# Second layer's product with W3: three rounded-float32 products of 128 columns each in place of one in float32

## The chip, the cores and the metric

One core of a Trainium2 chip runs the whole program. The metric is the device time of one execution in microseconds (us). TensorE multiplies matrices, ScalarE and VectorE empty its results out of PSUM, GpSimd does small work on the side, and DMA queues move data.

## The reference, cut to what matters

Four graph layers follow each other over 8 graphs of 1024 nodes with 128 features. Each adds its result to its input and normalises the rows. The change lies in the second one:

```python
def _L1_gnn_ref(x, adj, S, W1, W2, W3):          # called with adj twice: adj * S = adj * adj
    def _slconv(x, adj, S, W):
        support = jnp.einsum('bnf,fh->bnh', x, W)
        return jnp.einsum('nm,bmh->bnh', adj * S, support)
    h = jax.nn.relu(_slconv(x, adj, S, W1))      # W1: 128 x 256
    h = jax.nn.relu(_slconv(h, adj, S, W2))      # W2: 256 x 512
    return _slconv(h, adj, S, W3)                # W3: 512 x 128
```

## The kernel before

The second layer is the function `layer1`. It runs four trips over pairs of graphs (g = 0, 1); trips 1 to 3 are one hardware loop on ScalarE and VectorE, all four are one on TensorE. A trip is a list of 48 jobs. Each job fills one of the 8 PSUM banks (128 partitions by 512 columns of float32) and is emptied by ScalarE ("a"), by VectorE ("d") or by both ("ad"). The order of the work is that list: every engine goes through it in program order and waits by counters (`filled` for what TensorE has filled, `act_out` and `dve_out` for what has been emptied). On TensorE `free(job)` waits until the job 8 places back in the list has been emptied, and `emptied(job)` waits for an operand.

The jobs of a trip, in order, are `y1` (adjacency times x), `h1` (times W1, relu), `y2` (adjacency times h1), `h2` (times W2, relu), `s3` (times W3), `z` (adjacency times s3) and `o` (turn back to node rows, add, normalise). n counts the halves of 512 nodes. The tail of the `h2` and `s3` part stands as `h2(0,0)`, `h2(1,0)`, `s3(0,0)`, `h2(0,1)`, `s3(1,0)`, `h2(1,1)`, `s3(0,1)`, `s3(1,1)`, each written (g,n); an `h2` is four jobs of one bank each (q = 0 to 3), an `s3` is one.

Nearly all products of this layer are in "rounded float32" (fp32r). A value v is kept as hi (v rounded to fp32r, written by ScalarE) and lo (v - hi, written by VectorE in `low` or `low_relu`, which wait for ScalarE's copy). A product is then hi*hi + hi*lo + lo*hi. The product with W3 is the exception: `h2t` (relu of h2, one copy) and `w3` are plain float32, and an `s3` job is 16 matmuls (4 node tiles t by 4 quarters q of the 512 features). Each has a block of `h2t` of 128 by 128 as its stationary operand and 128 columns of `w3` as its moving one. In the trace a float32 matmul leaves two records for one instruction, an fp32r matmul one, so an `s3` job shows 32 records.

`zt` is the buffer that ScalarE fills in the `z` jobs. Before the first trip it also takes the loaded W1 and W2 (`w1_f`, `w2_f`), which `split_weights` on VectorE splits. In the last trip `split_scaled` on VectorE prepares the third layer's first input: it scales graph 0 into `xs`, which lies in `zt`, and splits it into `l2.x_hi` and `l2.x_lo`. ScalarE's first `z` job waits for that in the last trip. In the other trips `split_x` prepares the next two graphs at the same place of the list, ahead of `s3(0,1)`.

Of the kernel before, what the change touches and what calls it, by code (L numbers as in the profile page):

```python
# [18 lines left out]
F32R = mybir.dt.float32r  # L19
BF16 = mybir.dt.bfloat16  # L20
ALU = mybir.AluOpType
# [3 lines left out]
P = 128  # L25
# [563 lines left out]
def split_weights(nc, dve, pairs, sem):  # L589

    for n, (w, hi, lo) in enumerate(pairs):
        nc.vector.tensor_copy(hi, w).then_inc(sem, 1)
        dve.wait_ge(sem, 2 * n + 1)
        nc.vector.tensor_tensor(lo, w, as_f32(hi), ALU.subtract).then_inc(sem, 1)


def layer1(nc, W1, W2, W3, after, l2, keep):
# [12 lines left out]
        jobs += [(("y2", g, c, n), "ad") for n in range(HALVES) for c in range(B1)]  # L610

    def h2_jobs(g, n):
        return [(("h2", g, n, q), "a" if q % 2 == 0 else "d") for q in range(B2)]

    def s3_job(g, n):
        return [(("s3", g, n), "ad")]
# [9 lines left out]

    with ExitStack() as ctx:
        m = Mem(nc, ctx, "l1")
        zt = m.sb("zt", [P, G, HALVES, BANK])
        zt_flat = zt[:].rearrange("p g n c -> p (g n c)")  # L630
        w2_f, w1_f, xs = zt_flat[:, 0:B1 * H2], zt_flat[:, B1 * H2:B1 * H2 + H1], zt_flat[:, 0:BC]
        w1_hi, w1_lo = m.sb("w1_hi", [P, H1], F32R), m.sb("w1_lo", [P, H1], F32R)
        w2_hi, w2_lo = m.sb("w2_hi", [P, B1 * H2], F32R), m.sb("w2_lo", [P, B1 * H2], F32R)
        w3 = m.sb("w3", [P, B2, C])

        n_hi, n_lo = [keep.n_hi, m.sb("n_hi1", [P, NT * H1], F32R)], [keep.n_lo, m.sb("n_lo1", [P, NT * H1], F32R)]
        f_hi, f_lo = ([m.sb(f"f_{k}{g}", [P, B1 * N], F32R) for g in range(G)] for k in ("hi", "lo"))
        h2t = [m.sb(f"h2t{g}", [P, B2, BANK]) for g in range(G)]
        scratch = m.sb("scratch", [P, 2, P])
        edge, edge_inv, diag, dpart, deg, expo = (m.sb(n, [P, NT]) for n in ("edge", "edge_inv", "diag", "dpart", "deg", "expo"))  # L640
        y = m.sb("y", [P, 2, NT // 2, C])
# [10 lines left out]
        def bank(job):  # L652
            return ps[order.bank(job)]
# [7 lines left out]
        @block.sync  # L661
        def _(sp):
            sp.dma_start(w1_f, W1).then_inc(s["w_in"], 16)
            sp.dma_start(w2_f.rearrange("p (k h) -> p k h", h=H2), W2.rearrange("(k p) h -> p k h", p=P)).then_inc(s["w_in"], 16)
            sp.dma_start(w3[:], W3.rearrange("(k p) h -> p k h", p=P)).then_inc(s["w_in"], 16)
            n1, n2, p1, p2, w_qkv = after
            sp.dma_start(l2.w1_in[:], n1.rearrange("(k p) d -> p k d", p=P)).then_inc(s["next_in"], 16)
            sp.dma_start(l2.w2_in[:], n2).then_inc(s["next_in"], 16)
            for i, v in enumerate(p1):
                for k in range(l2.KH):  # L670
                    sp.dma_start(l2.p1[:, i, k:k + 1], v[k * P:(k + 1) * P].rearrange("(p o) -> p o", o=1)).then_inc(s["p_in"], 16)
            for k, v in enumerate(p2):
                sp.dma_start(l2.p2[:, k:k + 1], v.rearrange("(p o) -> p o", o=1)).then_inc(s["p_in"], 16)
            sp.dma_start(keep.w_qkv[:], w_qkv).then_inc(s["p_in"], 16)
            sp.wait_ge(s["p_in"], 16 * (3 * l2.KH + 4))

        @block.tensor
        def _(pe):
            pe.wait_ge(act_out, ap)
            pe.wait_ge(dve_out, dp)  # L680
            with pe.Fori(0, NB // G) as r:
# [37 lines left out]
                def s3(g, n):  # L719
                    job = ("s3", g, n)  # L720
                    free(job)
                    emptied(("h2", g, n, B2 - 2))
                    emptied(("h2", g, n, B2 - 1))
                    for t in range(4):
                        for q in range(B2):
                            last = nc.tensor.matmul(bank(job)[:, t * P:(t + 1) * P], h2t[g][:, q, t * P:(t + 1) * P], w3[:, q, :],
                                                    start=q == 0, stop=q == B2 - 1)
                    last.then_inc(filled, 1)

                for g in range(G):  # L730
                    pe.wait_ge(s["x_lo"], r * G + g + 1)
                    for n in range(HALVES):
                        over_nodes(("y1", g, n), g, BC, n)
                pe.wait_ge(s["w_split"], 4)
                for g in range(G):
                    for n in range(NT // 2):
                        job = ("h1", g, n)
# [52 lines left out]
        @block.scalar  # L790
        def _(act):

            for t in range(NT):
                if t >= 4:
                    act.wait_ge(s["rows"], t - 3)
                nc.scalar.activation(h2t[t % 4 // 2][:, t % 2 * 2:t % 2 * 2 + 2, :].rearrange("p q n -> p (q n)"), keep.neg_a[:, t, :],
                                     ACT.Copy, accum_out=keep.rows[:, t:t + 1]).then_inc(s["rows"], 1)
            act.wait_ge(s["rows"], NT)
            def copy_adjacency(mt):

                act.wait_ge(s["adj_ps"], mt + 1)
                nc.scalar.activation(keep.a2t[:, mt, :], turned(mt), ACT.Copy, scale=-1.0).then_inc(s["adj_act"], 1)

            def trip(r, last):
                def out(dst, job, func=ACT.Copy):
                    act.wait_ge(filled, r * pp + order.count("p", job))
                    nc.scalar.activation(dst, bank(job)[:], func).then_inc(act_out, 1)  # L807

                for job, by in order.jobs:
                    if "a" not in by:  # L810
                        continue
                    kind, g, n = job[0], job[1], job[-1]
                    if kind == "y1":
                        out(f_hi[g][:, n * BANK:(n + 1) * BANK], job)
                    elif kind == "h1":
                        out(n_hi[g][:, n * BANK:(n + 1) * BANK], job, ACT.Relu)
                    elif kind == "y2":
                        at = job[2] * N + n * BANK
                        out(f_hi[g][:, at:at + BANK], job)
                    elif kind == "h2":  # L820
                        out(h2t[g][:, n, :], job, ACT.Relu)
                    elif kind == "s3":
                        out(n_hi[g][:, n * BANK:(n + 1) * BANK], job)
                    elif kind == "z":
                        if last and (g, n) == (0, 0):
                            act.wait_ge(s["x2_lo"], 1)
                        out(zt[:, g, n, :], job)
                if last:
                    for mt in (0, 1, 2):
                        copy_adjacency(mt)  # L830
                for g in range(G):
                    for n in range(HALVES):
                        x_half = keep.x_all[:, bass.ds((r * G + g) * BC + n * BANK, BANK)].rearrange("p (t c) -> p t c", c=C)
                        norm.scalar(nc, act, y[:, n], x_half, (r * G + g) * HALVES + n, n)
                        if last and (g, n) != (1, 1):
                            copy_adjacency(4 + 2 * g + n)

            with act.Fori(0, TRIPS - 1) as r:
                trip(r, False)
            trip(TRIPS - 1, True)  # L840
# [35 lines left out]
        def _(dve):  # L876
# [42 lines left out]
            def trip(r, last):  # L919
# [11 lines left out]
                for job, by in order.jobs:  # L931
                    if job == ("s3", 0, 1) and not last:
                        for g in range(G):
                            split_x((r + 1) * G + g, g)
                    if job == ("s3", 0, 1) and last:
                        split_scaled()
                    if "d" not in by:
                        continue
# [2 lines left out]
                    if kind == "y1":  # L941
                        low(f_lo[g][:, part], f_hi[g][:, part], job)
                    elif kind == "h1":
                        low_relu(n_lo[g][:, part], n_hi[g][:, part], job)
                    elif kind == "y2":
                        at = job[2] * N + n * BANK
                        low(f_lo[g][:, at:at + BANK], f_hi[g][:, at:at + BANK], job)
                    elif kind == "h2":
                        dve.wait_ge(filled, r * pp + order.count("p", job))
                        nc.vector.tensor_scalar(h2t[g][:, n, :], bank(job)[:], 0.0, None, ALU.max).then_inc(dve_out, 1)  # L950
                    elif kind == "s3":
                        low(n_lo[g][:, part], n_hi[g][:, part], job)
                    elif kind == "o":
                        x_half = keep.x_all[:, bass.ds((r * G + g) * BC + n * BANK, BANK)]
                        dve.wait_ge(filled, r * pp + order.count("p", job))
                        group = (r * G + g) * HALVES + n
                        norm.wait_slot(dve, group)
                        nc.vector.tensor_tensor(y[:, n].rearrange("p t c -> p (t c)"), bank(job)[:], x_half, ALU.add).then_inc(dve_out, 1)
                        dve.wait_ge(dve_out, (r + 1) * dp + order.count("d", job))
                        norm.vector(nc, dve, y[:, n], group, n)  # L960
# [4 lines left out]
                dve.sem_inc(s[name], 1)  # L965
            split_x(1, 1)
            dve.wait_ge(s["w_in"], 48)
            split_weights(nc, dve, ((w1_f, w1_hi[:], w1_lo[:]), (w2_f, w2_hi[:], w2_lo[:])), s["w_split"])
            with dve.Fori(0, TRIPS - 1) as r:
                trip(r, False)  # L970
            dve.wait_ge(s["rows"], NT)
# [759 lines left out]
```

## Time and profile before

| what | value |
|---|---|
| time, median of 3 runs | 1518.44 us (1518.4 to 1518.57) |
| profiled execution, own time | 1518.86 us |
| profiled execution, span from first to last instruction | 1517.1 us |
| TensorE busy | 1415.6 us, 93% of the span |
| VectorE busy | 1031.8 us, 68% |
| ScalarE busy | 918.0 us, 61% |
| mean granted TensorE clock | 0.966 of full speed |
| second layer on TensorE | from about 331 us to about 743 us of the span |

The profile names engines PE (TensorE matmul), PEld (TensorE weight load), DVE (VectorE), ACT (ScalarE), POOL (GpSimd) and SP. Durations of matmuls overlap, since they are pipelined: what one costs in a row of many is the distance between starts, not its duration. Line numbers (L726) are those of the kernel before.

### The profile page before, as it was taken

What the parts mean: (1) busy time and instruction counts of PE and PEld (TensorE: products, weight loads), DVE (VectorE), ACT (ScalarE), POOL (GpSimd) and SP (SyncE); (2) the same over time, 40 slices, a digit from 0 to 9 for tenths busy, and PEclk for the clock granted to TensorE, in tenths of its full rate; (3) what the DMA queues carried; (4) which work ended last, traced back from release to release, by engine and by line L of the source; (5) the groups of instructions that cost most, each with busy time, mean ns of one, the idle gap of its engine ahead of it and who ended that gap; (6) DMA issues with size and microseconds to landing.
All of it is one profiled execution on the core that took longest, in us unless ns stands there. A gap on an engine that the chain in (4) does not pass through costs nothing. (4 is left out here: it accounts for less than half of the span.)

```text
span 1517.1 us, 27724 instructions
## 1 busy us (share of the span) xinstructions
PE 1415.6 (93%) x9364; PEld 1098.7 (72%) x9364; DVE 1031.8 (68%) x2085; ACT 918.0 (61%) x1673; POOL 276.6 (18%) x416
## 2 busy tenths in 40 slices
PE   5999999979999999999799843999999999999997
PEld 4888888868888888888688332666666666666665
DVE  5988888943332242342477663888888898888897
ACT  3666666762141141231323655989988898889896
POOL 2234444320010010010370032011111111111112
PEclk8999999999999999999899965999999999999999
DMA  7000000010000000000000003353333425151510
GB/s 225 1 1 1 0 0 0 0 38 1 1 1 0 0 0 0 0 0 0 0 1 0 0 0 69 94 124 83 99 101 87 119 64 144 41 147 36 146 40 15
DMA packets 39950, 63.73 MB, mean 42 GB/s; under 512 B 4896, under 2 KB 22688, under 8 KB 39840
## 3 DMA queue, kind: packets, MB, share of 16 engines
q1 hardware_dynamic: 39456, 61.56, 15.5%
q8 instruction: 59, 0.97, 0.3%
q10 hardware_dynamic: 384, 0.79, 0.2%
q14 instruction: 51, 0.42, 0.1%
HBM read 39.26 MB, written 18.87 MB: 38 GB/s over the span
## 5 line engine op out<-in xcount | busy, mean ns | idle before, releaser
L1630 DVE CUSTOM_DVE_ANT_0 l_e_s<-l_pS,keep_neg_a 128x1024 f32<-128x1024 f32 x256 | 311.9, 1218 | 32.0 <-PE l_pS L1506 28.4
L1578 ACT ACTIVATE l_e_s<-l_e_s,l_rmin 128x1024 f32<-128x1024 f32 x256 | 296.2, 1157 | 19.9 <-DVE l_rmin L1630 14.7
L1489 PEld LDWEIGHTS l_pE<-keep_ident,l_e_s 128*128 128x128 f32 x2048 | 221.7, 141 | 96.2 <-issue 85.9
L1489 PE MATMUL l_pE<-keep_ident,l_e_s 128*128 128x128 f32 x2048 | 279.7, 280 | 7.1 <-issue 4.3
L1506 PE MATMUL l_pS<-l_k,l_q 128*128 128x512 f32 x512 | 193.8, 460 | 8.2 <-DMA l_q<-l_lo_s 8.2
L1586 ACT COPY l_et<-l_pE 128x512 f32<-128x512 f32 x256 | 148.8, 581 | 31.8 <-PE l_pE L1489 29.7
L1639 DVE COPY l_et<-l_pE 128x512 f32<-128x512 f32 x192 | 132.0, 688 | 15.7 <-PE l_pE L1489 15.1
L1520 PE MATMUL l_pV<-l_et,l_v_n 128*32 128x256 f32 x2048 | 136.9, 385 | 0.0
L109 POOL TENSOR_TENSOR l_ln_ve<-l_ln_mv,l_ln_consts 128x2 f32<-128x2 f32 x64 | 12.8, 200 | 674.7 <-DVE l_ln_mv L96 674.7
L408 ACT ACTIVATE l_e_s<-l_e_s,l_rmin 128x1024 f32<-128x1024 f32 x64 | 73.8, 1153 | 83.1 <-DVE l_rmin L525 82.9
L347 PE MATMUL l_pV<-l_et,l_h_n 128*128 128x256 f32 x512 | 121.0, 379 | 1.4 <-DVE l_y L539 1.3
L347 PEld LDWEIGHTS l_pV<-l_et,l_h_n 128*128 128x128 f32 x512 | 96.5, 189 | 17.0 <-issue 2.1
L924 DVE TENSOR_TENSOR l_f_lo<-l_ps,l_f_hi 128x512 fp32r<-128x512 f32 x48 | 32.6, 690 | 111.7 <-ACT l_f_hi L807 111.7
L704 PE MATMUL l_ps<-graph_a2t,first_n_hi 128*128 128x512 f32 x256 | 101.4, 396 | 4.8 <-DVEq L965 4.8
L704 PE MATMUL l_ps<-graph_a2t,first_n_lo 128*128 128x512 f32 x256 | 100.6, 393 | 0.0
L704 PE MATMUL l_ps<-graph_a2t,l_n_lo 128*128 128x512 f32 x256 | 99.6, 389 | 0.0
L704 PE MATMUL l_ps<-graph_a2t,l_n_hi 128*128 128x512 f32 x256 | 99.6, 389 | 0.0
L1520 PEld LDWEIGHTS l_pV<-l_et,l_v_n 128*32 128x32 f32 x2048 | 53.9, 109 | 62.6 <-issue 37.3
L1506 PEld LDWEIGHTS l_pS<-l_k,l_q 128*128 128x128 f32 x512 | 80.8, 194 | 22.6 <-issue 17.5
L807 ACT ACTIVATE l_f_hi<-l_ps 128x512 fp32r<-128x512 f32 x48 | 28.0, 595 | 105.6 <-PE l_ps L704 105.4
L513 DVE TENSOR_TENSOR l_t_s<-l_pS,keep_neg_a 128x1024 f32<-128x1024 f32 x64 | 78.1, 1220 | 19.9 <-PE l_pS L334 19.8
L525 DVE CUSTOM_DVE_ANT_0 l_e_s<-l_e_s,l_t_s 128x1024 f32<-128x1024 f32 x64 | 79.7, 1245 | 0.2 <-DVE l_e_s L520 0.2
(239 smaller groups left out, 2727.2 us busy)
## 6 DMA issues: line engine op xcount, KB each, us to landing
l_k<-k_stage SPq DMA_DIRECT2D x28, 512.0 KB, 8.2
l_q<-q_stage SPq DMA_DIRECT2D x56, 256.0 KB, 5.0
keep_x_all<-in_x SPq DMA_DIRECT2D x8, 512.0 KB, 7.1
l_a_f<-in_adj SPq DMA_DIRECT2D x8, 512.0 KB, 9.8
out_x<-l_y SPq DMA_DIRECT2D x32, 128.0 KB, 1.9
k_stage<-l_hi_s SPq DMA_DIRECT2D x7, 512.0 KB, 2.7
k_stage<-l_lo_s SPq DMA_DIRECT2D x7, 512.0 KB, 3.6
q_stage<-l_hi_s SPq DMA_DIRECT2D x7, 512.0 KB, 2.7
```

The lines of the kernel that those rows point to most:

```text
L347: last = nc.tensor.matmul(pV[:, 0, :], h_n[par][:, j, :], et[ib % 2][:, j, :], start=j == 0, stop=j == NT - 1)
L408: nc.scalar.activation(e_s[:, st % 4, :], e_s[:, st % 4, :], ACT.Exp, bias=rmin[:, st:st + 1], scale=-1.0, accum_out=rsum[:, st:st + 1]).t ...
L513: nc.vector.tensor_tensor(t_s[:, st % 4, :], pS[st % 2][:].rearrange("p a b -> p (a b)"), keep.neg_a[:, st, :], ALU.mult).then_inc(s["t_do ...
L525: nc.vector.tensor_tensor_reduce(out=e_s[:, st % 4, :], in0=e_s[:, st % 4, :], in1=t_s[:, st % 4, :], scale=1.0, scalar=3e38, op0=ALU.add, ...
L704: last = nc.tensor.matmul(bank(job)[:], v[:, at:at + P], keep.a2t[:, t, n * BANK:(n + 1) * BANK], start=t == 0 and k == 0, stop=t == NT - ...
L1489: last = nc.tensor.transpose(pE[k][:, j * P:(j + 1) * P], e_s[:, st % 4, (4 * k + j) * P:(4 * k + j + 1) * P], keep.ident[:])
L1506: last = nc.tensor.matmul(pS[st % 2][:, k, :], q4[:, h, at:at + P], k4[par][:, h, k * BANK:(k + 1) * BANK], start=True, stop=True)
L1520: last = nc.tensor.matmul(pV[h * HD:(h + 1) * HD, :], v_n[par][:, j, h * HD:(h + 1) * HD], et[ib % 2][:, h, j, :], start=j == 0, stop=j == ...
L1578: nc.scalar.activation(e_s[:, st % 4, :], e_s[:, st % 4, :], ACT.Exp, bias=rmin[:, st:st + 1], scale=-1.0, accum_out=rsum[:, st // 8, st % ...
L1586: nc.scalar.copy(et[ib % 2][:, h, 0:4, i2 * P:(i2 + 1) * P], pE[0][:].rearrange("p (j i) -> p j i", i=P))\
L1630: nc.vector.tensor_tensor_reduce(out=e_s[:, st % 4, :], in0=pS[st % 2][:].rearrange("p a b -> p (a b)"), in1=keep.neg_a[:, 2 * ib + i2, :] ...
L1639: nc.vector.tensor_copy(et[ib % 2][:, h, 4:8, i2 * P:(i2 + 1) * P], pE[1][:].rearrange("p (j i) -> p j i", i=P))\
```

## The change

The activations after W2 are kept as hi and lo as everywhere else in the layer, and W3 is split as W1 and W2 are. An `s3` job becomes 48 fp32r matmuls of 128 moving columns in place of 16 float32 ones. Both engines empty every `h2` job: ScalarE writes hi, VectorE lo.

No new large buffer is made. The lo of graph g = 0 lies on `zt`, that of g = 1 on `l2.x_hi` and `l2.x_lo`. For that reason `split_scaled` moves behind both last `s3` jobs, and the loaded W3 goes through `zt` too.

```diff
     def h2_jobs(g, n):
-        return [(("h2", g, n, q), "a" if q % 2 == 0 else "d") for q in range(B2)]
+        return [(("h2", g, n, q), "ad") for q in range(B2)]
...
+        zt_at = -(-nc.sbuf_base // 32) * 32
         zt = m.sb("zt", [P, G, HALVES, BANK])
         zt_flat = zt[:].rearrange("p g n c -> p (g n c)")
+        w3_f = zt_flat[:, B1 * H2 + H1:B1 * H2 + H1 + B2 * C]
...
-        w3 = m.sb("w3", [P, B2, C])
+        w3_hi, w3_lo = m.sb("w3_hi", [P, B2 * C], F32R), m.sb("w3_lo", [P, B2 * C], F32R)
...
-        h2t = [m.sb(f"h2t{g}", [P, B2, BANK]) for g in range(G)]
+        h2_hi = [m.sb(f"h2_hi{g}", [P, B2, BANK], F32R) for g in range(G)]
+        h2_lo0 = nc.alloc_sbuf_tensor_at("l1_h2_lo0", [P, B2, BANK], F32R, offset=zt_at)
+
+        def h2_lo(g, q):
+            return h2_lo0[:, q, :] if g == 0 else (l2.x_hi, l2.x_lo)[q // 2][:, q % 2 * BANK:(q % 2 + 1) * BANK]
...
                         for q in range(B2):
-                            last = nc.tensor.matmul(bank(job)[:, t * P:(t + 1) * P], h2t[g][:, q, t * P:(t + 1) * P], w3[:, q, :],
-                                                    start=q == 0, stop=q == B2 - 1)
+                            hi, lo, w = h2_hi[g][:, q, t * P:(t + 1) * P], h2_lo(g, q)[:, t * P:(t + 1) * P], slice(q * C, (q + 1) * C)
+                            for k, (v, w3) in enumerate(((hi, w3_hi), (hi, w3_lo), (lo, w3_hi))):
+                                last = nc.tensor.matmul(bank(job)[:, t * P:(t + 1) * P], v, w3[:, w],
+                                                        start=q == 0 and k == 0, stop=q == B2 - 1 and k == 2)
...
-                pe.wait_ge(s["w_split"], 4)
+                pe.wait_ge(s["w_split"], 6)
...
-                        out(h2t[g][:, n, :], job, ACT.Relu)
+                        out(h2_hi[g][:, n, :], job, ACT.Relu)
...
-                    if job == ("s3", 0, 1) and last:
+                    if job == ("z", 0, 0) and last:
                         split_scaled()
...
-                        dve.wait_ge(filled, r * pp + order.count("p", job))
-                        nc.vector.tensor_scalar(h2t[g][:, n, :], bank(job)[:], 0.0, None, ALU.max).then_inc(dve_out, 1)
+                        low_relu(h2_lo(g, n), h2_hi[g][:, n, :], job)
...
-            split_weights(nc, dve, ((w1_f, w1_hi[:], w1_lo[:]), (w2_f, w2_hi[:], w2_lo[:])), s["w_split"])
+            split_weights(nc, dve, ((w1_f, w1_hi[:], w1_lo[:]), (w2_f, w2_hi[:], w2_lo[:]), (w3_f, w3_hi[:], w3_lo[:])), s["w_split"])
```

The first place is on TensorE, inside the loop over trips: the end of `h2(1,0)`, the job `s3(0,0)` and the start of `h2(0,1)`. `l_w_hi` and `l_w_lo` are the weights W2 at L714 and W3 at L735, `l_f_hi` and `l_f_lo` the values after `y2`. Before:

```order
L714 MATMUL l_ps<-l_f_hi,l_w_lo 128x512
L688 REGISTER_ALU x2
L726 MATMUL l_ps<-l_w,l_h2t 128x128 x16
L714 MATMUL l_ps<-l_f_hi,l_w_hi 128x512
L714 MATMUL l_ps<-l_f_lo,l_w_hi 128x512
```

The same place in the changed kernel, where `l_h_hi` is the new high part and `l_h_lo_2755` the low part that lies on `zt`:

```order
L721 MATMUL l_ps<-l_f_hi,l_w_lo 128x512
L693 REGISTER_ALU x3
L735 MATMUL l_ps<-l_w_hi,l_h_hi 128x128
L735 MATMUL l_ps<-l_w_lo,l_h_hi 128x128
L735 MATMUL l_ps<-l_w_hi,l_h_lo_2755 128x128
L735 MATMUL l_ps<-l_w_hi,l_h_hi 128x128
```

The three rows of L735 repeat 16 times for a job: 48 matmuls stand where 16 stood.

The second place is on VectorE in the last trip, from the four jobs of `h2(1,1)` to the first `o` job. Before:

```order
L924 TENSOR_TENSOR l_n_lo<-l_ps,l_n_hi 128x512
L950 TENSOR_SCALAR l_h2t<-l_ps 128x512 x2
L907 TENSOR_TENSOR l_zt<-keep_x_all,l_dinv 128x1024
L910 CAST l_x_hi<-l_zt 128x1024
L912 TENSOR_TENSOR l_x_lo<-l_zt,l_x_hi 128x1024
L924 TENSOR_TENSOR first_n_lo<-l_ps,first_n_hi 128x512
L924 TENSOR_TENSOR l_n_lo<-l_ps,l_n_hi 128x512
L958 TENSOR_TENSOR l_y<-l_ps,keep_x_all 128x512
```

In the changed kernel, where the low parts of `h2(1,1)` go to `l_x_hi` and `l_x_lo`:

```order
L933 TENSOR_TENSOR l_n_lo<-l_ps,l_n_hi 128x512
L937 SCALAR_TENSOR_TENSOR l_x_hi<-l_ps,l_h_hi 128x512 x2
L937 SCALAR_TENSOR_TENSOR l_x_lo<-l_ps,l_h_hi 128x512 x2
L933 TENSOR_TENSOR first_n_lo<-l_ps,first_n_hi 128x512
L933 TENSOR_TENSOR l_n_lo<-l_ps,l_n_hi 128x512
L916 TENSOR_TENSOR l_zt<-keep_x_all,l_dinv 128x1024
L919 CAST l_x_hi<-l_zt 128x1024
L921 TENSOR_TENSOR l_x_lo<-l_zt,l_x_hi 128x1024
```

VectorE has four instructions for the jobs where it had two, and the three of `split_scaled` (L907 to L912, now L916 to L921) stand behind those of the two last `s3` jobs.

## Rows read from the trace of the kernel before

**Rows 1.** The page: busy time, share of the span and instructions by engine.

```profile
PE 1415.6 (93%) x9364; PEld 1098.7 (72%) x9364; DVE 1031.8 (68%) x2085; ACT 918.0 (61%) x1673; POOL 276.6 (18%) x416
```

**Rows 2.** Windows: from:to, length, busy of PE, PEld, DVE, ACT, POOL (records), clock, DMA.

```profile
348.00:743.00 395.00, 394.27 (x2151) 341.21 (x2150) 129.86 (x288) 105.50 (x192) 22.21 (x55) 1.00 0.00 0
402.40:405.89 3.49, 3.49 (x34) 3.49 (x32) 0.69 (x1) 0.00 (x0) 0.00 (x0) 1.00 0.00 0
```

**Rows 3.** Waits of TensorE: us in total, times, longest.

```profile
PE l_ps L704 <- DVEq L965: 4.8, 1, 4.8
```

**Rows 4.** TensorE in order of time: start, us, record; one lone `s3`, then two together.

```profile
402.40 3.73 PE L726 MATMUL l_ps<-l_w,l_h2t 128*128 128x128 f32 x32
405.89 0.48 PE L714 MATMUL l_ps<-l_f_hi,l_w_hi 128*128 128x512 f32 x1
406.20 0.40 PE L714 MATMUL l_ps<-l_f_lo,l_w_hi 128*128 128x512 f32 x1
...
716.46 7.30 PE L726 MATMUL l_ps<-l_w,l_h2t 128*128 128x128 f32 x64
723.52 0.48 PE L704 MATMUL l_ps<-graph_a2t,first_n_hi 128*128 128x512 f32 x1
723.83 0.40 PE L704 MATMUL l_ps<-graph_a2t,first_n_lo 128*128 128x512 f32 x1
```

**Rows 5.** TensorE in order of time: fp32r of 256, float32 turns, fp32r of 512.

```profile
347.70 0.28 PE L742 MATMUL l_ps<-l_w_hi,l_f_hi 128*128 128x256 f32 x1
...
350.93 0.28 PE L742 MATMUL l_ps<-l_w_hi,l_f_hi 128*128 128x256 f32 x1
...
433.10 1.91 PE L770 MATMUL l_ps<-keep_ident,l_zt 128*128 128x128 f32 x16
...
687.52 0.39 PE L714 MATMUL l_ps<-l_f_hi,l_w_hi 128*128 128x512 f32 x1
...
698.18 0.39 PE L714 MATMUL l_ps<-l_f_hi,l_w_lo 128*128 128x512 f32 x1
```

**Rows 6.** Weight loads by line and form: busy us, mean ns, idle before.

```profile
L726 PEld LDWEIGHTS l_ps<-l_w,l_h2t 128*128 128x128 f32 x512 | 59.0, 192 | 0.9
L1520 PEld LDWEIGHTS l_pV<-l_et,l_v_n 128*32 128x32 f32 x2048 | 53.9, 109 | 62.6 <-issue 37.3 <-ACT l_et L1586 2.7
L742 PEld LDWEIGHTS l_ps<-l_w_hi,l_f_lo 128*128 128x128 f32 x64 | 12.3, 192 | 0.0
L770 PEld LDWEIGHTS l_ps<-keep_ident,l_zt 128*128 128x128 f32 x64 | 7.2, 140 | 0.5
```

**Rows 7.** VectorE in order of time around `s3(0,1)` of the first trip.

```profile
411.62 0.69 DVE L950 TENSOR_SCALAR l_h2t<-l_ps 128x512 f32<-128x512 f32 x1 [2.03 <-PE l_ps L714]
412.23 0.68 DVE L880 CAST first_n_hi<-keep_x_all 128x1024 fp32r x1
...
414.81 1.23 DVE L882 TENSOR_TENSOR l_n_lo<-keep_x_all,l_n_hi 128x1024 fp32r<-128x1024 f32 x1
415.96 0.68 DVE L924 TENSOR_TENSOR first_n_lo<-l_ps,first_n_hi 128x512 fp32r<-128x512 f32 x1
```

**Rows 8.** VectorE in order of time at the layer's start.

```profile
337.41 0.69 DVE L592 CAST l_w_hi<-l_zt 128x1024 fp32r<-128x1024 f32 x1
338.13 1.23 DVE L594 TENSOR_TENSOR l_w_lo<-l_zt,l_w_hi 128x1024 fp32r<-128x1024 f32 x1
340.17 0.69 DVE L924 TENSOR_TENSOR l_f_lo<-l_ps,l_f_hi 128x512 fp32r<-128x512 f32 x1 [0.81 <-ACT l_f_hi L807]
```

**Rows 9.** VectorE, ScalarE and TensorE in order of time in the last trip.

```profile
717.26 1.22 DVE L907 TENSOR_TENSOR l_zt<-keep_x_all,l_dinv 128x1024 f32<-128x1024 f32 x1
...
719.25 1.22 DVE L912 TENSOR_TENSOR l_x_lo<-l_zt,l_x_hi 128x1024 fp32r<-128x1024 f32 x1
...
727.51 0.60 ACT L807 ACTIVATE l_zt<-l_ps 128x512 f32<-128x512 f32 x1 [3.11 <-PE l_ps L704]
...
738.13 1.91 PE L770 MATMUL l_ps<-keep_ident,l_zt 128*128 128x128 f32 x16
```

More of the change, by code:

```diff
@@ L664, in _ @@
             sp.dma_start(w2_f.rearrange("p (k h) -> p k h", h=H2), W2.rearrange("(k p) h -> p k h", p=P)).then_inc(s["w_in"], 16)
-            sp.dma_start(w3[:], W3.rearrange("(k p) h -> p k h", p=P)).then_inc(s["w_in"], 16)
+            sp.dma_start(w3_f.rearrange("p (k h) -> p k h", h=C), W3.rearrange("(k p) h -> p k h", p=P)).then_inc(s["w_in"], 16)
             n1, n2, p1, p2, w_qkv = after
@@ L795, in _ @@
                     act.wait_ge(s["rows"], t - 3)
-                nc.scalar.activation(h2t[t % 4 // 2][:, t % 2 * 2:t % 2 * 2 + 2, :].rearrange("p q n -> p (q n)"), keep.neg_a[:, t, :],
+                nc.scalar.activation(h2_hi[t % 4 // 2][:, t % 2 * 2:t % 2 * 2 + 2, :].rearrange("p q n -> p (q n)"), keep.neg_a[:, t, :],
                                      ACT.Copy, accum_out=keep.rows[:, t:t + 1]).then_inc(s["rows"], 1)
```

## The prediction

> **What bounds the kernel now.** I read the page first: TensorE is busy for 1415.6 of 1517.1 us, the others far less [rows 1]. That is an average over four layers, so I cut out the second layer with windows. From 348 to 743 us TensorE is busy for 394.27 of 395.00 us at full clock (1.00), VectorE for 129.86 and ScalarE for 105.50 us [rows 2]. The list of TensorE's waits has one entry for this layer that matters, 4.8 us ahead of its first matmul, while the input is split [rows 3]. So the second layer lasts as long as TensorE's stream of matmuls. A matmul added there costs its full distance to the next, and work of a few us for VectorE or ScalarE costs nothing as long as it is ready before TensorE asks.
>
> Next I read what the product with W3 takes. A lone `s3` job starts at 402.40 and the next job at 405.89: 3.49 us for 32 records. The second matmul of that next job comes 0.31 us behind the first (405.89 to 406.20), where two fp32r matmuls of 512 columns otherwise lie 0.2268 us apart: (698.18 - 687.52) / 47 [rows 4, 5]. The first fp32r matmul behind a float32 job thus comes with a surcharge of about 0.08 us, which goes away with the float32 job. Counted from the job's start to that second matmul, less one normal distance, a lone job costs 3.80 - 0.227 = 3.573 us. The pair at the end of the trip costs 723.83 - 716.46 - 0.227 = 7.143 us. A trip has two lone jobs and one pair: 14.29 us, four trips 57.2 us. **That is all that the change takes away on the path: 57.2 us.**
>
> **What it adds on TensorE.** 16 `s3` jobs of 48 matmuls are 768 pairs of weight load and matmul. Each has its own stationary block of 128 by 128 and only 128 moving columns. No row shows an fp32r matmul of 128 columns, so its distance is bounded from its neighbours.
>
> - From below, by the columns. At 512 columns the distance is 0.2268 us, at 256 it is (350.93 - 347.70) / 27 = 0.1196 us [rows 5]. The 256 columns between them cost 0.1072 us, 0.419 ns each. Carried on to 128 columns this gives 0.1196 - 0.0536 = 0.066 us, if nothing but the columns counts.
> - From above, if a matmul of fewer columns costs no more than one of 256: 0.1196 us.
> - By the weight load. A float32 `s3` job has a load of the same block of four-byte values ahead of each record, and its records lie 3.49 / 32 = 0.109 us apart [rows 4]. A load of 128 columns lasts 192 ns in the records for float32 and fp32r alike, a load of 32 columns 109 ns [rows 6]: 83 ns for 96 columns, 0.86 ns each, so 0.111 us for 128 columns, if the rest of the record is a fixed part that overlaps. At 256 moving columns such a load hides behind the columns, at 128 it can't.
>
> The load is what I take to bind: a pair costs between 0.1092 (float32's pace for a load) and 0.1196 us (the distance at 256 columns, where fp32r has some 13 ns beyond its columns that may come on top of a load too). I take the middle, 0.1144 us, since nothing tells these two apart. 768 x 0.1144 = 87.9 us. The ends are 83.9 and 91.9 us.
>
> The Trainium skill has a rule against this change: "TensorE: Matmul & The Clock Gate", section "LDWEIGHTS (loading the stationary operand)", puts a load at its columns over 1.2 GHz, and the section on weight-path modes says that the fast load is not used for FP32. By that rule, as an estimate, a pair of 128 columns would take 107 ns and the 768 pairs 82 us, 25 us more than the float32 jobs. The load records of this case, 0.86 ns for a column, agree.
>
> **What it adds elsewhere, and what hides it.**
>
> - *Emptying `h2`.* An `h2` job is six matmuls, 6 x 0.2268 = 1.36 us on TensorE. ScalarE now needs 0.60 us for each (the copy of the same size in [rows 9]) and VectorE 0.69 us [rows 7], where each did every other one. Both keep pace. The low part is there 0.7 us later than the single copy was, but each `s3` job has a whole other job of at least 3 us between it and its operands. Cost 0. Without that cover it would be at most 0.7 us for each of 16 jobs, 11 us.
> - *`split_x` ahead of `s3(0,1)`.* It begins at 412.23 and the low part of `s3(0,1)` ends at 416.64; the `z` jobs that need it begin on TensorE after both last `s3` jobs, some 7 us behind 411.4 (the pair takes 7.06 us) [rows 4, 7]. With the extra low part VectorE comes about 0.7 us later, TensorE about 4 us later. Cost 0.
> - *`split_scaled` moved.* In the last trip it takes from 717.26 to 720.47, 3.2 us [rows 9]. It now starts after the last low part of `s3`, so ScalarE's first `z` copy comes at most 5 us behind TensorE instead of directly. Its reader is `o(0,0)`, which in the trace starts at 738.13, 10.6 us after that copy at 727.51 [rows 9], and ScalarE has 0.60 us of work in each 3.6 us. Cost 0; without the cover up to 3.2 us, once.
> - *W3's split at the start.* A cast and a subtraction of 512 columns: the cast at most 0.69 us (that of 1024 columns), the subtraction 0.69 us. They follow 339.36 and end by 340.8, and push VectorE's first low part of `y1` (340.17) by 0.6 us. TensorE asks for it and for the weights at `h1`, at 347.70 [rows 5, 8]. Cost 0.
>
> **The sum.** 87.9 - 57.2 = +30.7 us. The profiled execution took 1518.86 us by its own time, 1.8 us more than its span, and lies 0.42 us above the median of the runs shown; none of that changes with the edit. 1518.4 + 30.7 = **1549.1 us**, 2.0% slower. With the two ends of the pair's cost it is 1545.1 to 1553.1.
>
> **The rivals.** The price of a pair decides all. The break-even lies at 57.2 / 768 = 0.0745 us.
>
> *The load hides and only the columns count, so it gets faster.* At 0.066 us the 768 pairs take 50.7 us, 6.5 us less. `split_x` would then be late by some 0.1 us in three trips: about 1512.3 us, 0.4% faster. For it: loads do run under matmuls here, and the records of the turns show loads of 140 ns at the same block size [rows 6], so a load may be shorter than I take it for. Against it: the fp32r load shows 192 ns, like float32's. This is the rival on the other side, and it decides from 0.0745 us down. Chance 0.09, with 0.02 of no change beside it.
>
> *The load is hidden in part.* Halfway between 0.066 and 0.109, at 0.088 us, the pairs take 67.3 us: +10, 1528.5 us. The Trainium skill ("TensorE: Matmul & The Clock Gate", section "Back-to-back issue gap") has a stream of pairs at N = 128 sustain about 81 ns each; by that page, as an estimate, the sum would be +5 us. No row of this trace shows such a distance for a four-byte block. Chance 0.04.
>
> *Load and columns do not overlap.* 0.111 + 0.066 = 0.177 us, 135.9 us in all: +79, 1597 us. Against it: at 256 columns the same sum would be 0.231 us, and the row says 0.1196. Chance 0.05.
>
> *With few columns fp32r runs at float32's pace.* Then each of the three products costs what the one did, 2 records of 0.109 to 0.112 us: 3 x 57.2 = 171.6 us, +114, 1632.8 us. For it: every fp32r matmul of the trace has 256 columns or more, so nothing shows that the quick way holds below that. Against it: 512 and 256 lie on one line, and an fp32r matmul of 128 columns would cost nearly twice one of 256. Chance 0.20.
>
> The forecast's own case, 0.109 to 0.120 us a pair, keeps 0.60.
>
> **How the numbers follow.** A measurement of this kernel tells changes above 0.2%, 3 us, from none. Faster: 0.09. The same (a pair of 0.0706 to 0.0784 us): 0.02. Slower: 0.89, the sum of all the others. The likeliest case alone would have 1545 to 1553. It holds only 6 in 10, so the range must take in float32's pace: up to 1634. Below it goes to 1543, the likeliest case with 2 us for the edges of the jobs. It leaves out the hidden and half-hidden load, 0.15 together.
>
> **What would show it.** In the changed profile an `s3` job should take 5.2 to 5.7 us from its first record to the next job's, with 48 records about 0.11 us apart and weight loads of about 190 ns that follow each other without a gap; the pair at the trip's end 10.5 to 11.5 us. TensorE should have no new wait in the second layer, the clock should stay at 1.00 there, and what follows the layer should be shifted and otherwise unchanged. VectorE should have 32 more instructions for `h2` and two for W3. Records 0.066 us apart, or twice 0.11 us apart, would show me wrong at the one price that matters. A wait of TensorE on VectorE ahead of an `s3` or a `z` would show the cover misjudged.

## The result, and the profile after

The changed kernel takes 1549.26 us (median of 4 runs, 1548.93 to 1549.84), the kernel before 1518.51 us on the same chip (4 runs, 1518.40 to 1519.53). That is 30.75 us more, a ratio of 1.0193 with a 95% interval from 1.0180 to 1.0206. Forecast were 1549.1 us and +30.7 us.

The profiled execution took 1549.84 us by its own time and 1547.7 us by its span, where the span before was 1517.1 us. Busy time, share of the span and instructions by engine, from the page of the changed kernel:

```profile
PE 1443.1 (93%) x9620; PEld 1125.5 (73%) x9620; DVE 1055.5 (68%) x2119; ACT 936.9 (61%) x1705; POOL 276.2 (18%) x416
```

Against [rows 1], TensorE has 256 records more: 768 for `s3` where 512 stood. VectorE has 34 instructions more, 32 for `h2` and two for W3, and ScalarE 32 more. TensorE's busy time grew by 27.5 us, close to the whole loss.

Windows of the changed kernel: the second layer, the double `s3` job at the end of the first trip and that of the last (from:to, length, busy of PE, PEld, DVE, ACT and POOL with their records, granted clock, DMA share, GB/s).

```profile
348.00:774.00 426.00, 424.84 (x2426) 371.24 (x2425) 153.52 (x320) 125.94 (x227) 23.15 (x56) 1.00 0.00 0
415.75:426.42 10.67, 10.67 (x97) 10.66 (x96) 5.21 (x7) 1.19 (x2) 0.00 (x0) 1.00 0.01 2
742.58:753.25 10.67, 10.67 (x97) 10.67 (x96) 1.54 (x3) 1.19 (x2) 0.00 (x0) 1.00 0.00 0
```

In the second and third row the busy times of PE and PEld agree to 0.01 us: the records of the weight loads leave no gap in all 10.67 us, and the clock is at its upper level. In the layer as a whole TensorE stands still for 1.2 us of 426, where it was 0.7 of 395 [rows 2].

TensorE in order of time (start, us, record), a lone `s3` job of the first trip, the double job of the last, and the first turn of the last trip (that row is cut off where the view ends; only its start is used):

```profile
404.92 0.22 PE L735 MATMUL l_ps<-l_w_hi,l_h_hi 128*128 128x128 f32 x1
404.97 0.28 PE L735 MATMUL l_ps<-l_w_lo,l_h_hi 128*128 128x128 f32 x1
405.08 0.27 PE L735 MATMUL l_ps<-l_w_hi,l_x_hi 128*128 128x128 f32 x1
405.20 0.27 PE L735 MATMUL l_ps<-l_w_hi,l_h_hi 128*128 128x128 f32 x1
...
410.11 0.28 PE L735 MATMUL l_ps<-l_w_hi,l_x_lo 128*128 128x128 f32 x1
410.22 0.45 PE L721 MATMUL l_ps<-l_f_hi,l_w_hi 128*128 128x512 f32 x1
410.51 0.39 PE L721 MATMUL l_ps<-l_f_lo,l_w_hi 128*128 128x512 f32 x1
...
742.58 0.22 PE L735 MATMUL l_ps<-l_w_hi,l_h_hi 128*128 128x128 f32 x1
742.64 0.28 PE L735 MATMUL l_ps<-l_w_lo,l_h_hi 128*128 128x128 f32 x1
...
753.14 0.28 PE L735 MATMUL l_ps<-l_w_hi,l_x_lo 128*128 128x128 f32 x1
753.25 0.45 PE L711 MATMUL l_ps<-graph_a2t,first_n_hi 128*128 128x512 f32 x1
753.54 0.39 PE L711 MATMUL l_ps<-graph_a2t,first_n_lo 128*128 128x512 f32 x1
...
767.85 1.36 PE L779 MATMUL l_ps<-keep_ident,l_zt 128*128 128x128 f32 x11
```

Three things are to be read here, beside [rows 4].

- **The distance.** From the second matmul of the lone job to its 48th there are 46 steps: (410.11 - 404.97) / 46 = 0.1117 us. In the double job it is (753.14 - 742.64) / 94 = 0.1117 us. That is the price of a pair.
- **The first step of a job is shorter.** The second matmul comes 0.05 to 0.06 us behind the first (404.92 to 404.97, 742.58 to 742.64). With half the moving columns (`half_columns` below) it comes 0.03 us behind (404.03 to 404.06), so this step goes with the columns. That the loads of both had run under the 512-column matmul ahead of them is the likely reason, but it is not shown.
- **The surcharge stays.** The second 512-column matmul behind the job comes 0.29 us after the first (410.22 to 410.51, 753.25 to 753.54), not 0.227. It was 0.31 behind a float32 job.

A lone job takes 410.22 - 404.92 = 5.30 us instead of 3.49, a double one 10.67 instead of 7.06. Counted as in the prediction (to the second matmul behind it, less 0.227) they are 5.36 and 10.73 us. A trip has two of the first and one of the second, 21.46 us, and four trips 85.8 us where there were 57.2.

One weight load of the new form, and the waits of TensorE in this layer, in two views (load: busy us, mean ns, idle ahead; wait: us, times, longest):

```profile
L735 PEld LDWEIGHTS l_ps<-l_w_hi,l_h_hi 128*128 128x128 f32 x256 | 49.1, 192 | 0.5
```

```profile
PE l_ps L711 <- DVEq L973: 4.8, 1, 4.8
```

The load lasts 192 ns in its record as it did in float32 [rows 6], though loads follow each other every 112 ns: their records overlap. The wait ahead of the layer's first matmul is that of [rows 3], under a new line number, and no wait was added in this layer.

### The profile page after: what moved, and what is told of

Same layout as the page of the kernel before. It is cut to its first block and busy times, and to the rows that moved or that the text cites. A ratio compares the mean times of both kernels' runs of the same rounds, so it can differ in the third digit from the quotient of the medians.

```text
span 1547.7 us, 28366 instructions
## 1 busy us (share of the span) xinstructions
PE 1443.1 (93%) x9620; PEld 1125.5 (73%) x9620; DVE 1055.5 (68%) x2119; ACT 936.9 (61%) x1705; POOL 276.2 (18%) x416
## 5 line engine op out<-in xcount | busy, mean ns | idle before, releaser
L1514 PEld LDWEIGHTS l_pS<-l_k,l_q 128*128 128x128 f32 x512 | 80.8, 194 | 22.2 <-issue 17.5
```

Source lines behind the costliest of these rows:

```text
L1514: last = nc.tensor.matmul(pS[st % 2][:, k, :], q4[:, h, at:at + P], k4[par][:, h, k * BANK:(k + 1) * BANK], start=True, stop=True)
```

## The experiments

The first four ran on one chip, beside the kernel before at 1520.22 us (19 runs there). The last two ran on another, where it took 1520.05 us (15 runs). Each edit is to the changed kernel.

**Everything but the products** (`side_only`). `s3` multiplies only the high parts, with the 16 float32 matmuls of before. The splits, the second emptying of `h2`, the moved `split_scaled` and the placement of the low parts all stay. The two products with low parts are left out.

```diff
-                            for k, (v, w3) in enumerate(((hi, w3_hi), (hi, w3_lo), (lo, w3_hi))):
-                                last = nc.tensor.matmul(bank(job)[:, t * P:(t + 1) * P], v, w3[:, w],
-                                                        start=q == 0 and k == 0, stop=q == B2 - 1 and k == 2)
+                            last = nc.tensor.matmul(bank(job)[:, t * P:(t + 1) * P], as_f32(hi), as_f32(w3_hi[:, w]),
+                                                    start=q == 0, stop=q == B2 - 1)
```

> Everything of the change but TensorE's part: both engines empty every h2 job, W3 is split, split_scaled stands late; an s3 job is again 16 float32 matmuls (of the high parts alone, so the low parts are left out of the result). Theory (all of the loss is in TensorE's pairs of load and matmul, the rest is covered): 1518.5 us, within 0.2% of the kernel before, no new wait of TensorE. Rival (part of the loss comes from the work that VectorE and ScalarE got, or from the later split_scaled): above 1521.5 us, with a wait of TensorE on VectorE ahead of an s3 or z job.

Measured: 1521.38 us, ratio 1.0013 (1.0003 to 1.0022): 2 us more, at most 3, and just clear of nothing. In TensorE's timeline a lone job stands as before:

```profile
402.00 3.73 PE L734 MATMUL l_ps<-l_w_hi,l_h_hi 128*128 128x128 f32 x32
405.48 0.48 PE L721 MATMUL l_ps<-l_f_hi,l_w_hi 128*128 128x512 f32 x1
405.80 0.40 PE L721 MATMUL l_ps<-l_f_lo,l_w_hi 128*128 128x512 f32 x1
```

From the layer's first matmul to the first turn of its last `o` job it takes 406.44 us, where the kernel before takes 406.74. From the layer's first `h1` matmul on it is 390.43 us in both (347.30 to 737.73, and 347.70 to 738.13 before). TensorE has no new wait in this layer. So all 34 new instructions of VectorE and the two moves cost nothing there, and whatever the 2 us are, they lie outside. The loss in the layer is in the matmuls.

**Two products in place of three** (`two_products`). The product of the low part of h2 is left out: 32 matmuls a job.

```diff
-                            for k, (v, w3) in enumerate(((hi, w3_hi), (hi, w3_lo), (lo, w3_hi))):
+                            for k, (v, w3) in enumerate(((hi, w3_hi), (hi, w3_lo))):
```

(and `stop` at k == 1)

> The changed kernel without lo*hi: 32 matmuls of 128 columns in an s3 job instead of 48; the third product is left out of the result. Theory (each pair costs 0.1117 us, nothing is paid once a job): 256 pairs fewer are 28.6 us fewer, 1520.7 us, about the kernel before. Rival (a price once for each job, or a wait for the low part that only the third product reads): clearly off that, as 1510 us if a wait goes with it, or 1530 us if part of the loss is paid for each job.

Measured: 1522.15 us, ratio 1.0014 (1.0004 to 1.0024): 2.1 us more than before, where 2.2 was expected. No wait went away with the third product. TensorE in order of time:

```profile
394.00 0.22 PE L735 MATMUL l_ps<-l_w_hi,l_h_hi 128*128 128x128 f32 x1
394.06 0.28 PE L735 MATMUL l_ps<-l_w_lo,l_h_hi 128*128 128x128 f32 x1
...
397.41 0.28 PE L735 MATMUL l_ps<-l_w_lo,l_h_hi 128*128 128x128 f32 x1
397.52 0.45 PE L721 MATMUL l_ps<-l_f_hi,l_w_hi 128*128 128x512 f32 x1
```

32 pairs take 3.52 us and the 32 records of 16 float32 matmuls took 3.49 [rows 4]. So a pair costs the same whether it is half of a float32 matmul or an fp32r product. The price is linear in the number of pairs: 16 more of them a job make 5.30 - 3.52 = 1.78 us, 0.111 us each.

**Half the load** (`half_load`). The stationary block keeps its 128 rows but has only 64 columns; half the nodes are left out. Matmuls and moving columns stay.

```diff
-                                last = nc.tensor.matmul(bank(job)[:, t * P:(t + 1) * P], v, w3[:, w],
+                                last = nc.tensor.matmul(bank(job)[0:64, t * P:(t + 1) * P], v[:, 0:64], w3[:, w],
```

> The changed kernel with a stationary block of 64 columns instead of 128 in each of the 48 matmuls (half of the nodes of the product with W3 is left out); the moving columns stay 128. Theory (the weight load binds): the load halves, the columns bind at 0.066 us (53 ns of columns and the 13 ns that fp32r showed beside them), 768 pairs take 50.7 us instead of 86: 1514 us. Rival (128 moving columns in fp32r have this price by themselves): unchanged at 1549 us, pairs still 0.112 us apart.

Measured: 1511.35 us, ratio 0.9944 (0.9927 to 0.9960): 8.5 us less than before, where 4.5 was expected. TensorE in order of time:

```profile
394.27 0.22 PE L735 MATMUL l_ps<-l_w_hi,l_h_hi 128*64 128x128 f32 x1
394.33 0.22 PE L735 MATMUL l_ps<-l_w_lo,l_h_hi 128*64 128x128 f32 x1
...
395.71 0.22 PE L735 MATMUL l_ps<-l_w_hi,l_h_hi 128*64 128x128 f32 x1
```

The distance falls to (395.71 - 394.33) / 23 = 0.060 us, the job to 2.88 us. That is less than the 0.066 us of the expectation, and 768 times the difference is 4.6 us, about what it missed by. The loads, by line and form, show 135 ns in their records instead of 192:

```profile
L735 PEld LDWEIGHTS l_ps<-l_w_hi,l_h_hi 128*64 128x64 f32 x256 | 34.6, 135 | 0.5
```

With 128 columns moving as before, what went away is the load. That rules out float32's pace for the columns, and it rules out load and columns one after the other, which would have left some 0.11 us. The edit also halves the rows of the result that are written. That they set the distance is ruled out by the next run, which halves the result too and leaves the distance.

**Half the columns** (`half_columns`). The load stays at 128 columns and 64 columns move; half the features are left out.

```diff
-                                last = nc.tensor.matmul(bank(job)[:, t * P:(t + 1) * P], v, w3[:, w],
+                                last = nc.tensor.matmul(bank(job)[:, t * P:t * P + 64], v, w3[:, q * C:q * C + 64],
```

> The changed kernel with 64 moving columns instead of 128 in each of the 48 matmuls (half of the features of the product with W3 is left out); the stationary block stays 128 by 128. Theory (the weight load binds): unchanged at 1549 us, pairs 0.112 us apart. Rival (the moving columns bind, at about 0.87 ns each): pairs 0.056 us apart, 43 us less: 1506 us.

Measured: 1607.38 us, ratio 1.0585 (1.0567 to 1.0602). That is 87 us above the kernel before on the same chip, where the changed kernel is 31 above it on its own: some 56 us slower with half the columns, against an expectation of no change. Two views are needed. TensorE in order of time, in a job of the first trip:

```profile
393.79 0.28 PE L735 MATMUL l_ps<-l_w_hi,l_h_hi 128*128 128x64 f32 x1
...
396.69 0.28 PE L735 MATMUL l_ps<-l_w_hi,l_h_lo 128*128 128x64 f32 x1
...
423.89 0.40 PE L735 MATMUL l_ps<-l_w_hi,l_x_hi 128*128 128x64 f32 x1
424.10 0.40 PE L735 MATMUL l_ps<-l_w_hi,l_h_hi 128*128 128x64 f32 x1
```

The first two rows are 26 steps apart: 0.1115 us each. So the columns do not matter and the load sets the distance. The last two, 27 us later in the same trip, are 0.21 us apart. The windows say why (columns as above; the seventh value is the granted clock):

```profile
404.03:409.31 5.28, 5.28 (x50) 5.28 (x48) 0.85 (x2) 0.60 (x1) 0.00 (x0) 1.00 0.01 3
409.31:412.00 2.69, 2.69 (x9) 2.15 (x9) 0.69 (x1) 0.60 (x1) 0.00 (x0) 0.55 0.00 0
416.44:419.80 3.36, 3.36 (x32) 3.35 (x31) 2.66 (x5) 0.60 (x1) 0.00 (x0) 1.00 0.00 0
419.83:433.70 13.87, 13.87 (x67) 13.87 (x67) 2.52 (x3) 0.60 (x1) 0.00 (x0) 0.50 0.00 1
433.70:441.70 8.00, 8.00 (x30) 6.49 (x31) 0.69 (x1) 1.20 (x2) 0.00 (x0) 0.80 0.00 0
```

In this trip the clock is granted at 1.00 (2.4 GHz) through both lone jobs. It falls to 0.50 (1.2 GHz) behind the second and in the midst of the double job; windows with 0.55 and 0.80 hold stretches at both levels. In the three later trips the distance goes from 0.11 to 0.21 us already within each lone job. Of the layer's 12 stretches of `s3` only the very first passes without a slow stretch in it or behind it. TensorE did not stand still before it fell: its records fill every window, with matmuls of 64 columns behind loads of 128. The double job runs at full clock for its first 3.4 us; the rest of it and the first `z` matmuls behind it, up to 437.1, run at half the pace. At 0.50 the load too comes only every 0.21 us, so its pace follows the granted clock. This run therefore confirms the load as the bound at full clock by its rows, not by its time. The changed kernel moves 128 columns at the same distance and its clock stays at 1.00.

**The parts in bfloat16** (`bf16`). High and low parts of h2 and of W3 are bfloat16, with the same 48 matmuls a job. This changes the precision of this product. The low parts of h2 get buffers of their own.

```diff
-        w3_hi, w3_lo = m.sb("w3_hi", [P, B2 * C], F32R), m.sb("w3_lo", [P, B2 * C], F32R)
+        w3_hi, w3_lo = m.sb("w3_hi", [P, B2 * C], BF16), m.sb("w3_lo", [P, B2 * C], BF16)
...
-        h2_hi = [m.sb(f"h2_hi{g}", [P, B2, BANK], F32R) for g in range(G)]
-        h2_lo0 = nc.alloc_sbuf_tensor_at("l1_h2_lo0", [P, B2, BANK], F32R, offset=zt_at)
+        h2_hi, h2_low = ([m.sb(f"h2_{k}{g}", [P, B2, BANK], BF16) for g in range(G)] for k in ("hi", "low"))
```

> The changed kernel with the high and low parts of h2 and of W3 in bfloat16 instead of fp32r: the same 48 matmuls of 128 by 128 by 128 in an s3 job, half the bytes (what the two bfloat16 parts cannot hold of a float32 value is left out). Theory (the load of a four-byte block binds, not the count of instructions): a bfloat16 block loads faster, as in the bfloat16 turns of this kernel, 0.056 us apart; 768 pairs take 43 us against 57 for the float32 product: 14 us less than the kernel before, 1505 us on a chip where that takes 1519. Rival (any load of 128 columns takes 0.11 us): as the changed kernel, 2% slower than before.

Measured: 1510.05 us, ratio 0.9933 (0.9917 to 0.9948): 10 us less than before, where 14 was expected. TensorE in order of time, and the load by line and form:

```profile
393.79 0.22 PE L734 MATMUL l_ps<-l_w_hi,l_h_hi 128*128 128x128 bf16 x1
393.85 0.22 PE L734 MATMUL l_ps<-l_w_lo,l_h_hi 128*128 128x128 bf16 x1
...
395.24 0.22 PE L734 MATMUL l_ps<-l_w_hi,l_h_low 128*128 128x128 bf16 x1
```

```profile
L734 PEld LDWEIGHTS l_ps<-l_w_lo,l_h_hi 128*128 128x128 bf16 x256 | 25.1, 98 | 0.0
```

The distance is (395.24 - 393.85) / 25 = 0.0556 us and a job takes 2.66 us, 48 pairs in less than the 32 records of float32 took. The block has the same shape and half the bytes, and its load shows 98 ns instead of 192. The number of instructions is that of the changed kernel, so it is not a price of the instruction that sets the 0.112 us there. The moving side has half the bytes too, but `half_load` reaches 0.060 us with four-byte columns. Now `z` asks before VectorE has its low part, three times and 1.1 us in all (waits: us, times, longest):

```profile
PE l_ps L710 <- DVE first_n_lo L932: 1.1, 3, 0.4
```

So the cover that cost nothing in the changed kernel is thin: with a double job of under 6 us, `split_x` shows. The layer takes 395.73 us, 11.0 less than before. The pairs cost what was expected; these waits and the surcharge behind each job had been left out.

**W3 as the stationary side** (`turned`). All three fp32r products stay, but with blocks of W3 stationary and 512 nodes moving: 12 matmuls a job. ScalarE copies the result, and four float32 turns bring it back to rows of nodes. The list of jobs is moved about so that other matmuls cover the copy: `s3(0,0)` is turned behind `h2(0,1)`, `s3(1,0)` behind `h2(1,1)`, and `s3(1,1)` behind the first `z`.

```diff
+                        for k, (v, w3) in enumerate(((hi, w3_hi), (lo, w3_hi), (hi, w3_lo))):
+                            last = nc.tensor.matmul(bank(job)[:], w3[:, w], v, start=q == 0 and k == 0, stop=q == B2 - 1 and k == 2)
...
+                        last = nc.tensor.transpose(bank(job)[:, t * P:(t + 1) * P], s3t[g][:, n, t * P:(t + 1) * P], keep.ident[:])
```

> All three products kept, in fp32r, but with W3's block stationary and 512 nodes moving: 12 matmuls of 512 columns instead of 48 of 128, then ScalarE's copy and four float32 turns bring the result back to node rows; one s3 job stands behind the first z job to cover the copy. Theory (a load hides as soon as the columns outlast it): 12 x 0.2268 + 4 x 0.109 = 3.16 us for a job against 3.57 in the kernel before, with a surcharge of 0.08 us behind each group of turns 5 to 6 us less over 16 jobs: 0.3 to 0.4% faster than the kernel before. Rival (the copies between the two steps are not covered): at least 1 us of waits of TensorE on ScalarE or VectorE in each trip, no faster than before.

Measured: 1516.25 us, ratio 0.9975 (0.9966 to 0.9984), 0.25% faster than before; 0.3 to 0.4% was expected. The turns of a job in TensorE's timeline:

```profile
401.84 0.60 PE L745 MATMUL l_ps<-keep_ident,l_s3t 128*128 128x128 f32 x4
402.20 0.48 PE L738 MATMUL l_ps<-l_h_hi,l_w_hi 128*128 128x512 f32 x1
402.51 0.40 PE L738 MATMUL l_ps<-l_x_hi,l_w_hi 128*128 128x512 f32 x1
```

The four turns take 402.20 - 401.84 = 0.36 us, the 12 matmuls 2.7 to 2.9 us (12 x 0.2268 = 2.72). The layer takes 401.79 us, 4.95 less than before, and TensorE has no new wait in it: the copies are covered. The same three products therefore cost 30 us more or 5 us less than float32, according to how many loads they need and how many columns share one. Of all versions run, bfloat16 parts are the fastest, and this is the fastest that keeps the change's precision; both beat the kernel before.

## Why the prediction was right, and where it was off

**TensorE bounds the layer, and a matmul costs its full distance.** This held, but for the first matmuls behind each change of shape. The layer grew from 406.74 us (first matmul 331.39, last `o` 738.13) to 436.67 us (331.18 to 767.85), +29.9 us, with no new wait.

**What is taken away: 57.2 us.** The two products take 3.52 us for 32 pairs, next to 3.49, so the count of 32 records a job was right. One step in it missed: the surcharge on the matmul behind the job, about 0.08 us, was said to go away with float32. Some 0.06 us of it is still there behind fp32r matmuls of 128 columns. With 12 places that is +0.8 us. The first step of each of these 12 stretches, 0.06 us shorter than the others, gives 12 x 0.056 = 0.7 us back, which the prediction did not have either. The two nearly cancel.

**What is added: 768 pairs at 0.1144 us, 87.9 us.** The mechanism, a load too long for 128 columns to hide, is shown by two runs from two sides: half the load gives 0.060 us, half the columns still 0.1115. The size was a little off. A pair costs 0.1117 us, 85.8 us for all, 2.1 us less than forecast. The middle had been taken because fp32r has some 13 ns beyond its columns at 256 that might come on top of a load. They do not. The middle was not needed, either: [rows 4] have the price. The 0.1092 was one job divided by its records, and holds what a job pays or saves once. The double job less the lone one leaves that out: (7.06 - 3.49) / 32 = 0.1116 us, and the changed kernel has 0.1117. The line through the records of loads, 0.86 ns a column and 0.111 us for 128, hit it too.

In the Trainium skill, "TensorE: Matmul & The Clock Gate", the section "LDWEIGHTS (loading the stationary operand)" makes a load its columns over 1.2 GHz, as an estimate 107 ns here; the trace agrees within 5 ns at full clock. In the same page of the Trainium skill the section "Back-to-back issue gap" has pairs at N = 128 sustain about 81 ns: here it is 112 ns for four-byte blocks and 56 ns for bfloat16, and the measurement decides. The table in the section "Weight-path perf modes" of that page of the Trainium skill has a fast weight load that reads two bf16 values at once and brings no win for fp32; the 98 ns against 192 in the records agree.

**Everything else: 0.** Shown by `side_only`. In the changed kernel VectorE's last low part ahead of `z` in the first trip starts at 421.89 and takes 0.69 us, and `z` starts at 426.42:

```profile
416.58 0.69 DVE L937 SCALAR_TENSOR_TENSOR l_x_lo<-l_ps,l_h_hi 128x512 fp32r<-128x512 f32 x1 [0.67 <-ACT l_h_hi L816]
417.19 0.69 DVE L889 CAST first_n_hi<-keep_x_all 128x1024 fp32r x1
...
421.89 0.69 DVE L933 TENSOR_TENSOR first_n_lo<-l_ps,first_n_hi 128x512 fp32r<-128x512 f32 x1 [0.89 <-ACT first_n_hi L816]
```

The slow product makes its own cover: without it, as in the run with bfloat16, this chain comes too late. With `half_load` it is late by 0.14 us (the last step to `z` is 416.79 to 416.99 in the first trip, 0.20 us, and 0.06 in the last, which has no `split_x`), as the prediction said for pairs of about this price. In the last trip ScalarE's first `z` copy, now behind `split_scaled`, starts 757.92 - 753.25 = 4.67 us behind the first `z` matmul, where it was 727.51 - 723.52 = 3.99 us [rows 4, 9]. The first `o` follows `z` after 14.60 us, before after 14.61. ScalarE and VectorE in order of time:

```profile
756.67 1.22 DVE L921 TENSOR_TENSOR l_x_lo<-l_zt,l_x_hi 128x1024 fp32r<-128x1024 f32 x1
757.92 0.60 ACT L816 ACTIVATE l_zt<-l_ps 128x512 f32<-128x512 f32 x1 [3.88 <-DVE l_x_lo L921]
```

**The sum.** Counted as in the prediction, `s3` brings 85.8 - 57.2 = +28.6 us, not +30.7. Read from the layer's first `h1` to the first turn of its last `o` it is +29.0 (390.43 us before, 348.38 to 767.85 or 419.47 us after); the 0.4 between the two counts are hundredths at the edges of the jobs. The rest of the span's +30.6 us is in two pieces that the prediction did not have. The first `y1` of the layer is longer by 0.9 us (331.39 to 347.70 before, 331.18 to 348.38 after). The granted clock there differs: in 331 to 336 us 0.61 before and 0.50 after, in 336 to 341 us 1.00 and 0.93. In the experiments this stretch takes between 16.0 and 17.5 us. Behind the layer 0.9 us more passed (779.0 and 779.9 us from that turn to the end). Neither was isolated, and both are as large as the scatter between runs. That the total was hit to 0.2 us is therefore luck in part: the pairs were priced 2.1 us too high, and nearly as much came in elsewhere.

**The rivals.** The load is not hidden (0.066 us) nor in part (0.088 us): a pair as cheap as that comes only with half the stationary columns or half the bytes. The columns' own price was a little lower than the 0.066 us reckoned, since `half_load` has 0.060. Load and columns do overlap: one after the other would be 0.177 us. Float32's pace for few columns would be 0.22 us. It had the second largest chance, and at full clock every row of 128 or 64 columns speaks against it.

## What to carry to other kernels

Count loads, not only columns: a matmul of few moving columns costs what its stationary block takes to load, and three cheaper products then cost three loads. Put the side with few blocks on the stationary side and let the long side move, even if the result must be turned back, or halve the bytes of the stationary side where the precision allows. Price such a pair from matmuls of the trace that load a block of the same shape and size at full clock and move no more columns, here float32's, and take the difference between a long and a short row of them, which leaves out what each row pays once.

## What had not been expected of the hardware

- The clock can fall without a pause of TensorE. With 64 moving columns per load of 128 it fell from 1.00 to 0.50 in or behind 11 of the 12 stretches of such pairs, and the program became some 56 us slower than with 128 columns. With 128 columns the layer kept 1.00 from its first `h1` on, at a distance of 0.112 us and also at 0.056. Why 64 lose it stays open.
- The load's pace follows the granted clock: a pair that the load binds takes 0.1115 us at 1.00 and 0.21 us at 0.50.
- The longer step between the first and second 512-column matmul behind a job (0.29 to 0.31 instead of 0.227 us) comes behind fp32r matmuls of 128 columns as behind float32 ones.
